# Emptying two PSUM banks of transposed attention scores with one activation instead of two

### What is the reference?

```
x = x + 0.5 * ffn(layernorm(x))
x = x + attn(layernorm(x))
x = x + 0.5 * ffn(layernorm(x))

def attn(x):                       # H = 16 heads, head size 64, blocks BQ = BKV = 64
    q, k, v = x @ Wq, x @ Wk, x @ Wv
    def step((o, m, l), (kj, vj)): # over the blocks of keys
        s = q kj^T * scale
        m_new = max(m, max(s));  p = exp(s - m_new);  alpha = exp(m - m_new)
        l_new = alpha * l + sum(p)
        o_new = (alpha * o + p vj) / l_new
    return o @ Wo
```

### What was edited?

The two banks psB0 and psB1 become one tensor psB2 of two banks, with psB as views of its halves. `weighted(k)` is called for k = 0 and 2 alone; it waits until both groups k and k + 1 have their correction added, and one activation of 128 x 1,024 writes both into pT. The semaphore pT_s counts pairs of groups, so that TensorE waits for a pair where it waited for a group: before it overwrites either bank in `scoresT`, and before it multiplies either group in `pv`.

```diff
-        psB = [ctx.enter_context(nc.psum_tensor(f"psB{n}", [P, S], fp32)) for n in range(2)]
+        psB2 = ctx.enter_context(nc.psum_tensor("psB2", [P, 2, S], fp32))
+        psB = [psB2[:, n, :] for n in range(2)]
...
                 def weighted(k):
                     if is_unit(u):
-                        act.wait_ge(sT_ps, QT * u + k + 1)
-                        nc.scalar.activation(pTs[s % 2][:, k, :], psB[k % 2][:, :], ACT.Exp)\
+                        act.wait_ge(sT_ps, QT * u + k + 2)
+                        nc.scalar.activation(pTs[s % 2][:, k:k + 2, :], psB2[:, :, :], ACT.Exp)\
                             .then_inc(pT_s, 1)
...
                 if s % 2 == 0:
                     weighted(0)
-                    weighted(1)
                     last_output()
                     logs()
                     q_or_v()
                     exps(0)
                     weighted(2)
-                    weighted(3)
                     c_rows()
                     k_hi()
                     exps(1)
                 else:
                     weighted(0)
-                    weighted(1)
                     q_or_v()
                     logs()
                     exps(0)
                     weighted(2)
-                    weighted(3)
                     c_rows()
                     exps(1)
...
                         for k in ks:
-                            past(pe, pT_s, QT * u + k - 1)
+                            past(pe, pT_s, 2 * u + k // 2)
                             T.matmul(psB[k % 2][:, :], k_hl[tu][:, k * P:(k + 1) * P],
                                      q_hh[tu][:, :], start=True, stop=False)
...
-                        pe.wait_ge(pT_s, QT * u + k + 1)
+                        pe.wait_ge(pT_s, 2 * u + k // 2 + 1)
                         product(s // 2, k)
                     if s % 2 == 0 and k >= QT // 2 and is_pair(pair(i, s - 2)):
-                        pe.wait_ge(pT_s, QT * (u - 1) + k + 1)
+                        pe.wait_ge(pT_s, 2 * (u - 1) + k // 2 + 1)
                         product((s // 2 + 1) % 2, k)
...
             for k in range(QT // 2, QT):
-                pe.wait_ge(pT_s, QT * (UNITS - 1) + k + 1)
+                pe.wait_ge(pT_s, 2 * (UNITS - 1) + k // 2 + 1)
                 product((PAIRS - 1) % 2, k)
```

### What did one profiled run look like?

The page is one execution under the profiler, slowest core; times in us unless marked ns, Lnnn a source line. Parts: engine busy times, 40 slices in busy tenths (PEclk is TensorE's granted clock), DMA queues, the critical chain, the costliest instruction groups (busy, mean ns, idle before and its releaser), DMA issues.

```text
span 786.7 us, 12848 instructions
## 1 busy us (share of the span) xinstructions
PE 730.7 (93%) x3176; PEld 418.1 (53%) x3176; DVE 523.4 (67%) x1511; ACT 475.8 (60%) x872; POOL 225.5 (29%) x250
## 2 busy tenths in 40 slices
PE   1699859999999999999999999999999999996997
PEld 1599735544444454444445544445554444445997
DVE  4677766676657667665666767666666766176776
ACT  1333325777776777777677777767777777213332
POOL 3200003343433344343334434343443433000000
PEclk9899955999999999999999999999999999997999
DMA  7000035354654435454443545454454541000000
GB/s 224 0 1 2 0 78 136 81 149 95 159 119 122 127 86 143 105 147 118 127 118 95 138 105 147 118 131 109 104 134 105 148 118 29 1 0 1 15 13 27
DMA packets 60307, 72.28 MB, mean 92 GB/s; under 512 B 7680, under 2 KB 31488, under 8 KB 60288
## 3 DMA queue, kind: packets, MB, share of 16 engines
q1 hardware_dynamic: 57632, 70.81, 35.8%
q10 hardware_dynamic: 2656, 1.25, 0.6%
HBM read 4.40 MB, written 1.05 MB: 7 GB/s over the span
## 4 chain that ended last, share of the span: by engine, by line
PE 84%; DVE 5%; ACT 4%; issue 3%; DMA 2%; POOL 1%; ACTq 0%; POOLq 0%; DVEq 0%; SPq 0%
PE psY L922 15%; PE psA L944 10%; PE psB L962 8%; PE psB L953 8%; PE psA L941 8%; PE psB L868 5%; PE psA L1019 5%; PE psM L833 4%; PE psY L868 3%; PE psM L835 3%; PE psM L834 3%; PE psA L1075 3%; PE psA L835 2%; PE psA L833 2%; ACT q_lc L483 2%
## 5 line engine op out<-in xcount | busy, mean ns | idle before, releaser
L345 POOL TENSOR_TENSOR half<-e_sb 128x512 f32<-128x512 f32 x128 | 165.1, 1290 | 342.3 <-ACT e_sb L431 330.9
L431 ACT ACTIVATE e_sb<-psA,nm 128x512 f32<-128x512 f32 x256 | 161.1, 682 | 0.8
L718 DVE TENSOR_REDUCE bmax<-psA 128x16 f32<-128x1024 f32 x128 | 155.0, 1211 | 5.5 <-PE psA L944 5.5
L713 DVE TENSOR_REDUCE bsum<-half 128x16 f32<-128x512 f32 x128 | 87.2, 681 | 103.0 <-POOL half L345 100.9
L440 ACT ACTIVATE pT<-psB 128x512 f32<-128x512 f32 x256 | 142.8, 606 | 5.0 <-PE psB L962 2.3
L922 PE MATMUL psY<-pT,v_st 128*64 128x512 f32 x512 | 137.4, 617 | 0.5 <-ACT pT L440 0.5
L953 PE MATMUL psB<-q_hh,k_hl 128*128 128x512 f32 x256 | 108.0, 462 | 0.0
L962 PE MATMUL psB<-q_lc,k_hb 80*128 80x512 f32 x256 | 97.3, 421 | 6.9 <-ACT q_lc L483 6.8
L944 PE MATMUL psA<-k_hl,q_lc 64*128 64x512 f32 x256 | 95.8, 454 | 0.0
L941 PE MATMUL psA<-k_hl,q_hh 128*128 128x512 f32 x256 | 85.6, 416 | 1.9 <-DMA k_hl<-qk_pair 1.9
L401 ACT ACTIVATE e_sb<-psA 128x512 f32<-128x512 f32 x72 | 42.7, 599 | 73.3 <-PE psA L835 70.8
(11 more groups left out here) (130 smaller groups left out, 977.7 us busy)
## 6 DMA issues: line engine op xcount, KB each, us to landing
q_hh<-qk_pair SPq DMA_DIRECT2D x128, 128.0 KB, 2.3
k_hl<-qk_pair SPq DMA_DIRECT2D x128, 128.0 KB, 2.3
q_lc<-qk_pair SPq DMA_DIRECT2D x64, 128.0 KB, 2.3
k_hb<-qk_pair SPq DMA_DIRECT2D x64, 128.0 KB, 2.3
v_st<-v_next SPq DMA_DIRECT2D x32, 256.0 KB, 2.7
xs_hi<-xT_hi SPq DMA_DIRECT2D x15, 256.0 KB, 2.4
xs_lo<-xT_lo SPq DMA_DIRECT2D x15, 256.0 KB, 2.5
x<-in_L_attn_x SPq DMA_DIRECT2D x4, 256.0 KB, 5.0
```

Source lines behind the costliest of these rows:

```text
L345: pool.tensor_tensor(half[:, g, :, :], ev[:, :, 0:BLK // 2], ev[:, :, BLK // 2:BLK], ALU.add).then_inc(half_s, 1)
L431: ins = nc.scalar.activation(e_sb[:, g, (q % 2) * S:(q % 2 + 1) * S], psA[:, q, :], ACT.Exp, bias=nm[:, s % 2, q:q + 1])
L713: V.tensor_reduce(bsum[:, g * 2 * NBLK:(g + 1) * 2 * NBLK], half[:, g, :, :], AX.X, ALU.add).then_inc(bsum_s, 1)
L718: return post(V.tensor_reduce(bmax_n[:, g * 2 * NBLK:(g + 1) * 2 * NBLK], psA[:, 2 * g:2 * g + 2, :].rearrange("p t (j k) -> p (t j) k", k ...
```

### How fast was the old version?

| | before |
|---|---|
| median of three runs | 788.29 us (787.84 to 789.42) |
| span of the profiled execution | 786.7 us |
| that execution's granted TensorE clock | 0.966 of full speed |
| PE busy (matmul) | 730.7 us, 93% |
| ScalarE (ACT) busy | 475.8 us, 60% |
| VectorE (DVE) busy | 523.4 us, 67% |
| GpSimd (POOL) busy | 225.5 us, 29% |
| `weighted`, L440 | 256 activations, 142.8 us busy |
| chain of waits | PE 84%, DVE 5%, ACT 4%, issue 3% |

### Faster or slower?

The kernel now needs 1.3% more time.

| | before | after |
|---|---|---|
| median | 788.49 us (787.84 to 789.42, 4 runs) | 799.72 us (795.51 to 801.24, 4 runs) |
| ratio after / before | | 1.0133, 95% interval 1.0106 to 1.0160 |
| span of the profiled execution | 786.7 us | 799.4 us |
| `weighted`, ScalarE busy | 142.8 us in 256 activations | 131.6 us in 128 |
| waits of TensorE's weight loads for psB on `weighted` | 2.7 us, 4 times | 9.7 us, 32 times |

The kernel is 1.3% slower: 11.2 us by the medians where about 6 were forecast, and 12.7 in the two profiled executions. ScalarE does save 11 us of busy time, and none of it reaches the end.

The account below looks back on a forecast made before the run. TensorE was taken to set the pace (84% by the chain of waits), with ScalarE on its path in even slots. 32 even slots times 0.2 us, about 6 us on 788.3, gave 794.5 us, range 790.5 to 798.

Parts of the forecast that it names:

- the later start: End of even slots: one 1,024-column exponential must await both groups, starting about 413.39 instead of 413.13, costing 0.26 us.
- the saving by merging: ScalarE, end of even slots: one wide exponential takes about 1.04 us against 1.10 for two, giving back 0.06 us.
- the shift: Even slots: the exponential's end and the copy of the correction rows come 0.2 us later.
- the sum: Whole kernel: 32 even slots times 0.2 us, about 6 us on 788.3, giving 794.5 us.
- a later end in odd slots: Odd slots: ScalarE idles 0.98 us before the copy of the correction rows, so ending later costs nothing.
- the first product of an odd slot: Odd slots: TensorE's first product now needs the whole pair; a further wait could add some, no size given.
- The prediction's rival: Even slots: wide exponential takes 0.85 us or less, time stays near 788 us; within 0.2% given 0.11.

### Why the prediction had the mechanism right and the size wrong

**The main cause of the loss: the merged exponential starts later, on a path that has no slack in even slots.** (The attention works on one unit in each slot, and even and odd slots alternate.) The last activation pair of an even slot started when its first group of keys was ready and ran into the second; merged, it starts only when the second is ready. What follows on ScalarE is the copy of the correction rows from psA into q_lc, and TensorE waits for that copy before its next correction matmul. With the two activations left as they were and only the first made to wait for the second group, the kernel took 798.38 us where the kernel before took 789.10, a loss of 9.3 us; the change itself lost 11.2 (799.72 against 788.49). With the pair put back in that one place and merged everywhere else it took 792.01, a loss of 2.9.

**The step that was right.** The prediction put the later start at 0.26 us, the saving by merging at 0.06 and the shift at 0.2 us for each even slot. Measured are a start 0.04 us behind the matmul's end instead of 0.21 ahead of it, 1.03 us against 1.09 to 1.10, and a shift of 0.18. In the trace the loop from unit 4 to 60 grew by 6.08 us. The saving is small because two activations in a row already overlap: one takes 606 ns, and the second adds only about 0.49 of busy time to the pair. The Trainium skill ("ScalarE: Activation LUTs", section "What ACT_TABLE_LOAD costs") says the same: about 186 ns and 0.833 ns a column without a pointer operand, and about 93 ns of overlap between neighbours. By that page one of 1,024 columns is estimated at 1,039 ns and a pair of 512 at 1,132; the trace has 1,028 and 1.09 to 1.10 us, so it agrees within 4%, and the saving is rather 0.06 to 0.07 us than 0.09.

**The step that failed: the sum.** It took 0.2 us for each of 32 even slots, 6 us (6.4 without rounding), as the whole loss. It put the odd slots at nothing, and the first and last units at no more than the middle of the loop. The loss was 11.2 us.

The even slots by themselves came out near the forecast, in part by luck: 28 of them at 0.18 us and three at 0.3 to 0.4. In the two traces, which are 12.7 us apart, they make 6.2 us: 5.0 in units 4 to 60, 0.74 in the first four units and 0.42 in the last four. What the sum left out is 1.7 us in the odd slots (1.1 of it in units 4 to 60) and about 1.0 for a longer wait in the last odd slot. A further 2.0 us went where TensorE ran longer at half clock, in the first slot and the last, and 1.9 ahead of the first copy, where nothing had changed; these 3.9 us are not shown to come from the change.

With the change in the loop alone the kernel lost 6.55 us, with the change in the first four and the last four units alone 3.79 us. Those eight units were not priced by themselves, and they pay more each:

- In the first even slot the two exponentials of the kernel before started 0.92 us apart, so the merged one loses a longer head start than in the middle. Timeline of that slot, first of the kernel before, then of the kernel after; the row of psA from ctile is the transpose that the copy of the correction rows reads:

```profile
136.57 0.61 ACT L440 ACTIVATE pT<-psB 128x512 f32<-128x512 f32 x1
...
137.29 0.60 PE L1019 MATMUL psA<-ident,ctile 128*80 128x128 f32 x4
...
137.49 0.60 ACT L440 ACTIVATE pT<-psB 128x512 f32<-128x512 f32 x1 [0.31 <-PE psB L962]
...
138.11 0.59 ACT L483 ACTIVATE q_lc<-psA 16x512 fp32r<-16x512 f32 x1
```

```profile
139.66 0.60 PE L1016 MATMUL psA<-ident,ctile 128*80 128x128 f32 x4
...
139.85 1.02 ACT L441 ACTIVATE pT<-psB 128x1024 f32<-128x1024 f32 x1 [1.30 <-PE psB L959]
...
140.90 0.59 ACT L484 ACTIVATE q_lc<-psA 16x512 fp32r<-16x512 f32 x1
```

  Before, half of the exponential was done before the wait, of 0.31 us; after, none is, and the wait is 1.30. From the start of the transpose to the copy it is 138.11 - 137.29 = 0.82 us before and 140.90 - 139.66 = 1.24 after: 0.42 us for one slot instead of 0.2. The eight traces bear this out: the four in which this exponential keeps its early start have 0.82 to 0.85 us here, the four in which it starts late 1.24 to 1.31.

  The whole distance from the copy of unit 0 (129.03 and 130.90) to this one grew by 0.92 us, from 9.08 to 10.00. The other 0.50 us is the clock. The slot begins with a granted clock of 0.50 (512 columns take 0.43 us from start to start instead of 0.23), and the rise to 1.00 came 6.9 us after the copy of unit 0 before and 8.1 us after it in the kernel after. The stretch from that copy to the transpose is 8.26 us before and 8.76 after, and 8.46 with the change in the loop alone, so it varies where the slot is unchanged too.

- In the last four units TensorE has no projections left, so nothing stands between an exponential and the product that needs it. Timelines of the last odd slot, first before, then after:

```profile
670.21 1.09 ACT L440 ACTIVATE pT<-psB 128x512 f32<-128x512 f32 x2 [0.59 <-PE psB L962]
670.95 1.08 PE L922 MATMUL psY<-pT,v_st 128*64 128x512 f32 x4 [0.54 <-ACT pT L440]
```

```profile
680.67 1.02 ACT L441 ACTIVATE pT<-psB 128x1024 f32<-128x1024 f32 x1 [0.82 <-PE psB L959]
681.84 1.98 PE L919 MATMUL psY<-pT,v_st 128*64 128x512 f32 x4 [1.21 <-ACT pT L441]
```

  The first product needed one group and waited 0.54 us; now it needs the pair and waits 1.21. Of the last three distances between copies the first, over an even slot, grew by 0.42 us, the second, over an odd slot, by 0.45, and the third not at all. Two experiments tell these apart: with only the late start in even slots the first grew by 0.48 and the second by 0.02, with the release by pairs alone the first by nothing and the second by 0.50. So the odd slot pays for the release and not for the late start.

**The remark that was right but left without a size.** The prediction held that a later end in odd slots costs nothing, because ScalarE has slack there; the slack did hold (0.98 us shrank to 0.55). But it also said that the first product of an odd slot, which now needs the whole pair, could add some. With the release by pairs alone (two activations, early start) the kernel took 794.08 us instead of 789.10, and odd slots of the middle were 0.06 and 0.15 us longer in turn. In the kernel after the wider, shorter activation takes part of that back, and 0 and 0.08 us remain. With the change in the loop alone the 0.08 was absent from the trace; why it comes and goes was not settled.

**The other way out.** The prediction's rival, an exponential of 0.85 us or less, didn't occur: 1.03 us.

**What stays open.** In the kernel after, the products of the last odd slot ran at half rate, 1.98 us for four instead of 1.08 (granted clock 0.50 instead of 1.00); from the last copy to the first output matmul it took 9.29 us, 6.80 before. With groups 2 and 3 of even slots put back the same section took 7.79 us at full rate, so about 1.0 of the 2.5 us is the wait, and about 1.5 the rate. The last products also ran at half rate with the change in the loop alone, where the last four units are as before, so the drop is not shown to come from the change. How often it falls to an execution isn't known, so the 3.79 us that the ends lost by the medians is not divided further.

### What carries over to other kernels?

Before merging two instructions, ask when each input is ready: the merged one starts with the last, and the time that the first ran ahead is lost unless the engine behind it has slack. Here the merge saved 0.06 us and the lost head start cost 0.24, and the place where the next instruction fed the pacing engine counted most: a merge in the other three places, with the release by pairs, cost 2.9 us together. Price what waits for the merged output as well; here that was the first product of an odd slot. And price the first and last rounds of a pipeline by rows of their own: eight of 64 units paid about a third of this loss (3.79 of 10.3 us).

### What did the runs show of the hardware that was not expected?

Near the end of the attention TensorE waits 0.5 to 1.2 us for the exponential before the products of the last odd slot. In four of the eight profiles the matmuls behind that wait ran at half rate, in the other four they did not. Stretches of the kernel before, then of the kernel after, around the last odd slot (busy us and count for PE, PEld, DVE, ACT, POOL; then granted clock, DMA share, GB/s):

```profile
669.00:681.00 12.00, 11.24 (x36) 4.39 (x36) 0.00 (x0) 3.36 (x6) 0.00 (x0) 1.00 0.01 1
```

```profile
679.00:691.00 12.00, 10.48 (x32) 3.96 (x31) 0.00 (x0) 3.24 (x4) 0.00 (x0) 0.86 0.01 1
691.00:703.00 12.00, 12.00 (x32) 5.51 (x31) 4.62 (x25) 0.60 (x1) 0.00 (x0) 1.00 0.00 0
```

0.86 is a mean of stretches at 2.4 and at 1.2 GHz (granted clock 1.00, and 0.50 between 682.3 and 684.3 us); in the next stretch the clock is back at 1.00. The length of the wait doesn't decide it: with the change in the loop alone the same products took 1.97 us after a wait of 0.54, and with the pair put back in even slots 1.08 us after a wait of 1.20, as these rows show, first of the former, then of the latter:

```profile
676.85 1.97 PE L935 MATMUL psY<-pT,v_st 128*64 128x512 f32 x4 [0.54 <-ACT pT L453]
```

```profile
672.18 1.08 PE L924 MATMUL psY<-pT,v_st 128*64 128x512 f32 x4 [1.20 <-ACT pT L446]
```
